# Last attention: two head pairs' scores in five full PSUM banks per row half instead of six

### What is the reference?

```python
Q, K, V = split_heads(x @ Wq), split_heads(x @ Wk), split_heads(x @ Wv)   # [16, 16, 512, 8]
Q, K = _rope(Q), _rope(K)
scores = jnp.einsum('bhqd,bhkd->bhqk', Q, K) / jnp.sqrt(jnp.float32(d_k))
causal = jnp.tril(jnp.ones((S, S), dtype=bool))
scores = jnp.where(causal[None, None], scores, -jnp.inf)
attn = jax.nn.softmax(scores, axis=-1)
out = jnp.einsum('bhqk,bhkd->bhqd', attn, V)
return out.transpose(0, 2, 1, 3).reshape(B, S, D) @ Wo
```

### Which lines change?

For the causal attention without a bias, a pair's tiles become 512, 384+128 and 256 wide; the 256-wide tiles of the two pairs share one bank. A group then has five units of 512 columns per row half where it had six tiles. The mask product is issued once per bank and half of the mask; where a bank holds two diagonal blocks, its moving operand is the mask read twice (broadcast) and its output the two blocks at a stride. The two first PV pieces both come in the second step, MT stays after the second, OT after the fourth, and what came after the sixth (WO, BT, RA, RB) comes after the fifth. VectorE's division by the sums comes right after their reciprocal and no longer one step later. VectorE's maxima keep their number and widths; the low part of the shift stays behind the maxima of the third step.

```diff
+    packed = causal and bias is None
+    if packed:
+        tiles = [[(0, 512, 0, 0)], [(0, 384, 1, 128), (384, 128, 3, 384)], [(0, 256, 2, 256)]]
+        s_tiles = [[(0, 512, 3)], [(0, 128, 0), (128, 384, 2)], [(0, 256, 1)]]
+        pv_pieces = [[], [(0, 0, 256), (0, 256, 512)], [(1, 128, 512)], [(2, 256, 512)], [(3, 384, 512)]]
+        misc_at = dict(MT=1, OT=3, WO=4, BT=4, RA=4, RB=4)
+    elif causal:
         tiles = [[(0, 512, 0, 0)], [(0, 384, 1, 128)], [(0, 256, 2, 256), (256, 128, 3, 384)]]
...
+    if packed:
+        units = [((0, 0),), ((0, 1),), ((0, 2), (1, 2)), ((1, 0),), ((1, 1),)]
+    else:
+        units = [((pair, i),) for pair in range(2) for i in range(NTILE)]
+    UNITS = len(units)
     RING = 3
-    USES_OF_GROUP = 4 * NTILE
+    DIVIDED = misc_at["OT"] + (0 if packed else 1)
+    USES_OF_GROUP = 2 * UNITS
...
-                for at, width, c in s_tiles[i]:
-                    mm = pe.matmul(s_ps[:, slot, at:at + width], s_q[rows, g % 2, pair, c * P:(c + 1) * P],
-                                   s_k[rows, g % 2, pair, 0:width], start=True, stop=True)
+                for pair, i, base in in_bank(u):
+                    for at, width, c in s_tiles[i]:
+                        mm = pe.matmul(s_ps[:, slot, base + at:base + at + width],
+                                       s_q[rows, g % 2, pair, c * P:(c + 1) * P],
+                                       s_k[rows, g % 2, pair, 0:width], start=True, stop=True)
...
-                                       start=True, stop=not masked and not parts)
+                                       start=piece == 0 or not packed, stop=not packed and not parts)
...
-                    for k in range(2 if masked else 0):
-                        for r in heads:
-                            rows = slice(HALF * r, HALF * r + HALF)
-                            mm = pe.matmul(out[r][:, 0:P], w["ident16"][rows, k], w["mask_t"][rows, k],
-                                           start=False, stop=(k == 1))
-                            if last and k == 1:
-                                mm.then_inc(t_mm, 1)
+                for k in range(2 if packed else 0):
+                    diagonals = [at for _, at, _, _, _ in pieces]
+                    for r in heads:
+                        rows = slice(HALF * r, HALF * r + HALF)
+                        onto, over = bank_of[r][:, 0:P], w["mask_t"][rows, k]
+                        if len(diagonals) == 2:
+                            onto = bank_of[r].rearrange("p (m t) -> p m t", t=P)[:, 0:diagonals[1] // P + 1:diagonals[1] // P]
+                            over = over.unsqueeze(1).to_broadcast([HALF, 2, P])
+                        mm = pe.matmul(onto, w["ident16"][rows, k], over, start=False, stop=(k == 1))
+                        if k == 1:
+                            mm.then_inc(t_mm, 1)
...
-                    tile = t_ps[:, bank(v, g, pair, i, r), 0:tile_width[i]]
+                    tile = t_ps[:, bank(v, g, at, r), 0:pairs * tile_width[i]]
+                    if pairs == 2:
+                        exps = probs[:, g % 2].rearrange("p (q r) t -> p q r t", r=2
+                                                         )[:, :, r, tile_at[i]:tile_at[i] + tile_width[i]]
+                        tile = tile.rearrange("p (q t) -> p q t", q=2)
...
-                    if at == misc_at["OT"] + 1 and g % 2 == 1 and started >= 3:
+                    if at == DIVIDED and g % 2 == 1 and started >= 3:
                         divide(b, g - 2) if g >= 2 else divide(b - 1, g + 2)
```

More of the change, by code:

```diff
@@ L1067, in attend @@
     AHEAD = 2
-    if causal:
+    packed = causal and bias is None
[5 more added lines that the diff above has]
+    elif causal:
         tiles = [[(0, 512, 0, 0)], [(0, 384, 1, 128)], [(0, 256, 2, 256), (256, 128, 3, 384)]]
         s_tiles = [[(0, 512, 3)], [(0, 128, 0), (128, 384, 2)], [(0, 256, 1)]]
-        pv_pieces = [None, (0, 0, 256), (0, 256, 512), (1, 128, 512), (2, 256, 512), (3, 384, 512)]
+        pv_pieces = [[], [(0, 0, 256)], [(0, 256, 512)], [(1, 128, 512)], [(2, 256, 512)], [(3, 384, 512)]]
         misc_at = dict(MT=1, OT=3, WO=5, BT=5, RA=5, RB=5)
@@ L1075, in attend @@
         s_tiles = [[(0, T, c)] for c in range(4)]
-        pv_pieces = [None, (0, 0, 512)] + [(c, at, at + 256) for c in range(1, 4) for at in (0, 256)]
+        pv_pieces = [[], [(0, 0, 512)]] + [[(c, at, at + 256)] for c in range(1, 4) for at in (0, 256)]
         misc_at = dict(MT=1, OT=3, WO=6, BT=7, RA=6, RB=6)
@@ L1088, in attend @@
     BY_DVE, BY_POOL, LATE = set(), set(), None
-    EXP_ORDER = list(itertools.product(range(2), range(NTILE)))
+    EXP_ORDER = [unit[0] for unit in units]
     if bias is not None:
@@ L1104, in attend, with bank, in_bank @@
     TURNS = [(0, 1)] if causal else [(0,), (1,)]
-    def bank(v, g, pair, i, r):
-        return (USES_OF_GROUP * (4 * v + g) + 2 * NTILE * pair + 2 * i + r) % RING
+    def bank(v, g, u, r):
+        return (USES_OF_GROUP * (4 * v + g) + 2 * u + r) % RING
+    def in_bank(u):
+        return [(pair, i, tile_width[i] * k) for k, (pair, i) in enumerate(units[u])]
     with core.phase() as ph:
@@ L1333, in _, with scores_s, t_bank_free @@
             pe.wait_ge(zeroed, 4)
-            def scores_s(b, v, k, pair, i, r):
+            def scores_s(b, v, k, u, r):
                 bb, g = spread(b, k)
-                if pair == 0 and i == 0 and r == 0:
+                if u == 0 and r == 0:
                     pe.wait_ge(s_loaded[g % 2], 64 * (2 * bb + g // 2) + 64)
-                pe.wait_ge(s_read, USES_OF_GROUP * (4 * bb + g) + 2 * NTILE * pair + 2 * i + r + 1)
-                slot = bank(v + k // 4, g, pair, i, r)
+                pe.wait_ge(s_read, USES_OF_GROUP * (4 * bb + g) + 2 * u + r + 1)
+                slot = bank(v + k // 4, g, u, r)
                 rows = slice(HALF * r, HALF * r + ROWS)
-                for at, width, c in s_tiles[i]:
-                    mm = pe.matmul(s_ps[:, slot, at:at + width], s_q[rows, g % 2, pair, c * P:(c + 1) * P],
-                                   s_k[rows, g % 2, pair, 0:width], start=True, stop=True)
+                for pair, i, base in in_bank(u):
[3 more added lines that the diff above has]
+                                       s_k[rows, g % 2, pair, 0:width], start=True, stop=True)
                 mm.then_inc(s_mm, 1)
-            def t_bank_free(b, g, pair, i, r):
-                back = 2 * NTILE * pair + 2 * i + r - RING
+            def t_bank_free(b, g, u, r):
+                back = 2 * u + r - RING
                 group = 4 * b + g
@@ L1354, in t_bank_free @@
                     back, group = back + USES_OF_GROUP, group - 1
-                pair_was, i_was, r_was = back // (2 * NTILE), back % (2 * NTILE) // 2, back % 2
+                (pair_was, i_was), r_was = units[back // 2][0], back % 2
                 if (pair_was, i_was) in BY_DVE:
@@ L1361, in t_bank_free, with scores_t @@
                     pe.wait_ge(expd, exp_no(group, pair_was, i_was, r_was))
-            def scores_t(b, v, g, pair, i, heads):
-                if pair == 0 and i == 0 and 0 in heads:
+            def scores_t(b, v, g, u, heads):
+                if u == 0 and 0 in heads:
                     pe.wait_ge(t_loaded[g % 2], 96 * (2 * b + g // 2) + 96)
-                banks = [bank(v, g, pair, i, r) for r in range(2)]
                 for r in heads:
[L1368 to L1373, removed]
+                    t_bank_free(b, g, u, r)
+                bank_of = [t_ps[:, bank(v, g, u, r), :] for r in range(2)]
+                (pair, i), last = units[u][0], len(units[u]) * len(tiles[units[u][0][1]]) - 1
+                parts = 3 if bias is not None and (pair, i) not in BY_DVE | BY_POOL else 0
+                pieces = [(pair, base + at, width, c, first)
+                          for pair, i, base in in_bank(u) for at, width, c, first in tiles[i]]
+                for piece, (pair, at, width, c, first) in enumerate(pieces):
+                    out = [bank_of[r][:, at:at + width] for r in range(2)]
                     for r in heads:
@@ L1377, in scores_t @@
                                        t_q[rows, g % 2, pair, first:first + width],
-                                       start=True, stop=not masked and not parts)
-                        if last and not masked and not parts:
+                                       start=piece == 0 or not packed, stop=not packed and not parts)
+                        if piece == last and not packed and not parts:
                             mm.then_inc(t_mm, 1)
@@ L1388, in scores_t @@
                                                start=False, stop=done)
-                                if last and done:
+                                if piece == last and done:
                                     mm.then_inc(t_mm, 1)
-                    for k in range(2 if masked else 0):
-                        for r in heads:
-                            rows = slice(HALF * r, HALF * r + HALF)
```

(56 more changed lines are left out.)

### What does the profiler show before the change?

One profiled execution on the slowest core, in us unless ns is written; L12 is line 12 of the kernel. 1 busy time (PEld: TensorE's weight loads), 2 busy tenths in 40 slices (PEclk: granted clock), 3 DMA queues, 4 the chain that ended last, 5 costly groups with the idle time before them and its releaser, 6 DMA issues. The chain is left out here.

```text
span 4735.1 us, 90789 instructions
## 1 busy us (share of the span) xinstructions
PE 3965.9 (84%) x29059; PEld 1981.8 (42%) x29060; DVE 3240.4 (68%) x7580; ACT 2953.4 (62%) x6013; POOL 2373.1 (50%) x2953
## 2 busy tenths in 40 slices
PE   7489999889577777778899999969976888887797
PEld 4144444553222222236323322229953333333796
DVE  3388888448799999974399988861146877775113
ACT  7388888767666666656767777753323655555332
POOL 3166666211799988941304444444536154455452
PEclk9699999999899999999989999989988998988898
DMA  7633333005200010000733332326646333332566
GB/s 248 170 89 84 89 83 90 17 0 195 80 29 28 28 39 32 28 0 2 255 86 84 84 88 80 86 63 211 212 158 228 102 91 94 92 90 69 187 213 198
DMA packets 500317, 485.90 MB, mean 103 GB/s; under 512 B 160195, under 2 KB 434756, under 8 KB 499809
## 3 DMA queue, kind: packets, MB, share of 16 engines
q1 hardware_dynamic: 481744, 443.29, 31.3%
q0 software_dynamic: 18160, 37.42, 2.2%
HBM read 321.07 MB, written 159.42 MB: 101 GB/s over the span
## 5 line engine op out<-in xcount | busy, mean ns | idle before, releaser
L1623 ACT ACTIVATE p_probs<-p_t_ps 128x512 f32<-128x512 f32 (+1 forms) x2048 | 1030.1, 559 | 500.5 <-PE p_t_ps L1394 182.9
L1413 PE MATMUL p_o_ps<-p_probs,p_v_st 128*32 128x256 f32 (+3 forms) x8704 | 746.7, 417 | 1.4 <-ACT p_probs L1608 1.0
L1376 PE MATMUL p_t_ps<-p_t_q,p_t_k 50*128 50x512 bf16 (+3 forms) x3072 | 571.1, 341 | 168.9 <-ACT p_probs L1623 98.1
L1719 DVE TENSOR_REDUCE p_row_max<-p_s_ps 128x1 f32<-128x512 f32 x1024 | 633.5, 678 | 85.4 <-PE p_s_ps L1343 65.2
L1343 PE MATMUL p_s_ps<-p_s_k,p_s_q 48*128 48x512 bf16 (+3 forms) x3072 | 639.1, 343 | 47.2 <-DVE p_row_max L1716 27.4
L2420 POOL TENSOR_TENSOR p_dbx<-p_dtx,p_b_sb 128x512 f32<-128x512 f32 x512 | 635.5, 1273 | 42.7 <-DVE p_state L2469 39.9
L2469 DVE TENSOR_TENSOR_SCAN p_state<-p_da,p_dbx 128x1024 f32<-128x1024 f32 x256 | 583.7, 2280 | 21.3 <-issue 18.4
L1716 DVE CUSTOM_DVE_ANT_0 p_tried<-p_s_ps,c_mask_row 128x512 bf16<-128x512 f32 (+3 forms) x1024 | 444.6, 486 | 153.0 <-PE p_s_ps L1343 99.9
L1716 DVE CUSTOM_DVE_ANT_0 p_tried<-p_s_ps,p_s_bias 128x512 bf16<-128x512 f32 (+3 forms) x1024 | 440.6, 481 | 128.6 <-PE p_s_ps L1343 126.4
L1279 POOL TENSOR_TENSOR p_probs<-p_probs,xn 128x384 f32<-128x384 f32 (+1 forms) x384 | 408.9, 1093 | 162.0 <-ACT p_probs L1621 161.8
L2242 PE MATMUL p_y_ps<-p_prod,c_ident 128*128 128x512 f32 x1024 | 484.2, 594 | 3.4 <-DVE p_gated L2486 3.4
(11 more groups left out here) (308 smaller groups left out, 7228.4 us busy)
## 6 DMA issues: line engine op xcount, KB each, us to landing
p_wb<-in_w SPq DMA_DIRECT2D x142, 512.0 KB
p_s_q<-stack_q SPq DMA_DIRECT2D x384, 96.0 KB
p_s_k<-stack_k SPq DMA_DIRECT2D x384, 96.0 KB
p_t_q<-stack_q SPq DMA_DIRECT2D x384, 96.0 KB
p_t_k<-stack_k SPq DMA_DIRECT2D x384, 96.0 KB
mamba_inputs<-p_out SPq DMA_DIRECT2D x16, 1536.0 KB, 5.6
p_raw<-routed_rows SPq DMA_DIRECT2D x142, 130.0 KB
stack_q<-p_parts SPq DMA_DIRECT2D x48, 384.0 KB
```

Source lines behind the costliest of these rows:

```text
L1376: mm = pe.matmul(out[r], t_k[rows, g % 2, pair, c * P:(c + 1) * P], t_q[rows, g % 2, pair, first:first + width], start=True, stop=not mask ...
L1413: mm = pe.matmul(o_ps[32 * j:32 * j + 32, at:to], v_st[:, g % 2, c, j, :], probs[:, g % 2, j, place[c] + at - first:place[c] + to - first] ...
L1623: act.activation(exps, tile, ACT.Exp, scale=scale).then_inc(expd, 1)
L1719: read = dve.tensor_reduce(found, scores, X, ALU.max)
```

### How long did it take before?

| what | value |
|---|---|
| whole span: PE / DVE / ACT / POOL busy | 84% / 68% / 62% / 50% |
| L1394 mask products on PE, inside this attention, 4050 to 4350 us | x868, 59.7 us busy, 228 ns mean |
| 40 us from 4140: PE / DVE / ACT / POOL busy | 33.60 / 29.00 / 22.66 / 19.80 us |
| 40 us from 4180: PE / DVE / ACT / POOL busy | 32.58 / 28.21 / 22.75 / 21.20 us |
| granted TensorE clock, every 40 us from 4060 to 4340 | 0.87 |
| ACT waiting for "remote", 4050 to 4350 us | 49.6 us in 14 waits, longest 4.4 |
| first T of a group (50x512 on PE) starts at | 4207.22, 4215.98, 4225.74, 4237.56, 4251.60 us |

### Faster or slower?

The kernel needs nearly the same time, 0.4% more.

The changed kernel takes 4761.67 us (median of 10 runs, 4750.94 to 4770.17) against 4741.64 us of the kernel before (10 runs, 4733.56 to 4747.38): ratio 1.004, 95% interval 1.003 to 1.0051. It is slower by 0.4%. The profiled execution has a span of 4766.7 us where it was 4735.1 us, and the 31.6 us more lie in the last attention: from the first T of its first group to that of its last but one, 62 groups on, it takes 701.6 us where it took 668.1 us.

What follows compares the result with a forecast made beforehand. TensorE's program order was taken to set the pace. Per sequence 4 x 0.15 + 2 x 0.39 less 0.25, about 1.1 us, taken as 0.8, times 16 about 12 us off 4739: 4727 us, range 4702 to 4749.

Steps and rivals of the forecast that it cites:

- this chain: Shift's store and load for the next group: store about 1.25 us later, next T free at about 9.0 us.
- estimate of 1.7 us for the load: Shift's load, from its issue until it lands before the next group's T: about 1.7 us.
- The wait of 0.56 us behind the first step: TensorE's wait for the first exp, behind the first, unaccompanied step of a group: 0.56 us, claimed to stay.
- overruns the shortest group, 8.76 us, by about 0.25, and the others hardly: Next T free at about 9.0 us, held against the shortest group of 8.76 us: about 0.25 us over.
- The penalty: Loss from the shift's chain overrunning the shortest group: 0.25 us taken off the gain of a sequence.
- The gain side: TensorE's savings per sequence: 4 x 0.15 us for products and start-up, 2 x 0.39 us for the division.
- The part for fewer mask products: TensorE, 12 of 32 mask products dropped per group: with one step's start-up, 0.15 us per group saved.
- The part for the division: VectorE's earlier division takes away TensorE's 0.39 us wait in two of four groups: 0.2 us per group.
- The forecast's other side: Shift lands a further 0.7 us late, bounding three groups of four: 4761 us; slower by over 0.3%, chance 0.17.

### Why was the prediction wrong?

**The main cause.** The changed kernel is slower because a transfer that fed the next group's first product came to lie on the path. VectorE turns the maxima of the next group of heads into a "shift" in two parts, high and low; it is stored to DRAM and loaded again for that group's first score product (T). In VectorE's order the change put four 256-wide maxima instead of two in front of the low part, and in TensorE's order both first products with the values (PV) in front of the scores that these maxima read. So the store left 5.96 us into a group instead of 4.69, and TensorE waited 54.3 us in the attention for the load, where it had waited 2.0. With VectorE's low part moved ahead of those maxima, and nothing else, the changed kernel took 4708.84 us instead of 4761.67, and this wait fell to 4.0 us. The kernel before, with only its store held back to 6.23 us, took 4762.85 us instead of 4741.59.

**What held.** The prediction named this chain as what stood against the gain, put the store 1.25 us later (measured 1.27) and the next T at about 9.0 us into the group (measured 9.0 to 9.1 where nothing else disturbed). Its estimate of 1.7 us for the load, for which it named no row, came out too: 1.81 us from issue to T. The wait of 0.56 us behind the first step stayed, as forecast.

**The step that failed** is the comparison that followed: the chain "overruns the shortest group, 8.76 us, by about 0.25, and the others hardly". It held the new chain against the group lengths of the kernel before, though the same change shortens and shifts the groups. Without the chain on the path the packed order needs 7.86 us (first group of a sequence), about 8.5 (third) and 8.83 (fourth), where the kernel before had 11.6, 8.7 and 9.8 on the average from the fourth sequence on. The first group is the largest part of the error, and shortening alone does not explain it: its 11.6 us held a stall of some 3.4 us, under which a late load hides, and in the packed order that stall falls into the second group (17.0 us long and not 14.0). Against 9.1 us all three are too short, so the chain bounded three groups of four and ate the whole gain. The penalty was put at 0.25 us a sequence, 4 us in all. Measured between the two packed kernels, with and without the chain on the path, it is 4761.67 - 4708.84 = 53 us, 3.3 us a sequence.

**What made the penalty larger than the plain overrun.** The overrun in three groups, from 7.86, 8.5 and 8.83 to 9.1 us, is 1.24 + 0.6 + 0.27 = 2.1 us. TensorE's clock accounts for more. Timeline of PE in the changed kernel behind one of the waits, and the busy times of two stretches of it (PE, PEld, DVE, ACT, POOL, then granted clock, DMA share and GB/s):

```profile
4198.73 0.39 PE L1395 MATMUL p_t_ps<-p_t_q,p_t_k 50*128 50x512 bf16 x2 [1.72 <-DMA p_t_q<-shifts]
...
4200.01 0.61 PE L1395 MATMUL p_t_ps<-p_t_q,p_t_k 50*128 50x384 bf16 x4 [0.56 <-ACT p_probs L1650]
...
4201.40 1.93 PE L1436 MATMUL p_o_ps<-p_probs,p_v_st 128*32 128x256 f32 x16
4203.27 0.29 PE L1451 MATMUL p_misc<-c_ident,p_row_max 128*16 128x128 f32 x1
```

```profile
4200.00:4203.30 3.30, 3.29 (x29) 1.39 (x29) 2.42 (x12) 1.93 (x4) 0.68 (x2) 0.50 0.69 198
4203.50:4209.00 5.50, 5.37 (x69) 2.96 (x68) 4.74 (x23) 3.53 (x8) 0.16 (x2) 1.00 0.01 3
```

The granted clock falls to 0.50, the 1.2 GHz level, 1.2 us behind the wait of 1.72 us and stays there until 4203.3 us: the 16 PV products take 1.93 us instead of 1.07, the transpose of the maxima comes 4.54 us into the group instead of 3.05, the store at 7.46 instead of 5.96, and the group lasts 10.64 us instead of 9.1. The next group's T follows at 4209.37 us without a wait: TensorE's own slowed work and the delayed chain end together. Not every wait is followed by such a fall: behind the one of 1.32 us before the T at 3714.69 the clock stays at 1.00. The Trainium skill, TensorE: Matmul & The Clock Gate, section "HAM oscillation — how this bites in real kernels", describes a DMA wait in every tile that makes the next tile start at the lower clock each time; here the trace agrees behind the wait of 1.72 us (0.50) and not behind that of 1.32.

In the changed kernel the transpose came later than 4 us in 24 of 63 groups; in the kernel before it did in 2, in the packed one with the low part early in 15. The whole attention can be split by TensorE's busy time, in the changed kernel (first row) and with the low part early (second row), nearly the same products in both:

```profile
3700.00:4372.00 672.00, 535.92 (x5905) 246.06 (x5901) 470.48 (x2108) 373.73 (x845) 285.51 (x622) 0.86 0.33 88
3700.00:4311.00 611.00, 501.57 (x5881) 236.72 (x5878) 475.54 (x2101) 371.09 (x844) 284.76 (x622) 0.91 0.36 97
```

Of the 61 us between these two profiled executions, 34 are TensorE busy for longer (535.92 against 501.57) at a mean granted clock of 0.86 instead of 0.91, and 27 are TensorE standing still for longer (136.1 against 109.4). So by estimate more than half of the penalty is the clock, and the rest plain wait.

**The gain side** was right in kind and too small. It was put at 0.15 us a group for fewer products and one step less, and 0.39 us in two groups of four for the earlier division, 1.4 us a sequence or 22 us. With the chain out of the way in both orders it measured 4744.21 - 4708.84 = 35 us.

The part for fewer mask products was worth next to nothing: with 32 of them a group instead of 20 the ratio to before was 0.9927 against 0.9936, and undisturbed groups were 0.01 to 0.02 us longer. The prediction had priced four of them at 0.28 us, the time until the last ends; as they overlap with what follows, the next operation starts 0.12 us after the first (4216.20 to 4216.32 us in the kernel before).

The part for the division was about right: it was put at 16 x 2 x 0.39 = 12 us, and the waits for it fell from 11.6 to 1.3 us. What the prediction did not see is that with five steps the division has to come early. In the packed kernel with the low part early, the division put back one step gave a ratio of 1.0141 instead of 0.9936, by estimate 0.0205 x 4741 = 97 us: its wait became 1.69 us, followed by the lower clock.

The rest of the gain is not more overlap. Between the kernel before and the packed one with the low part early, TensorE's idle time in the attention did not fall (102.8 us of 640, 109.4 of 611); its busy time did, from 537.17 to 501.57 us, at the same mean granted clock of 0.91. What the waits for the exp and the division lost, the waits put down to "issue" gained (7.7 to 63.9 us). Which part of the packing shortens it was not tried.

**The forecast's other side.** The prediction's strongest way to a slower kernel was this chain, bounding three groups of four, at 4761 us; the measured time is 4761.67 us. That the chain bounds three groups was right. That the number agrees is luck: it came from a load landing 0.7 us later, 34 us lost and 12 gained, where the load took 1.81 us against 1.7 and the runs show 53 us lost and 35 gained.

**Open.** TensorE, VectorE and ScalarE stand still together for some us at the end of the first group of a sequence or in the second, while GpSimd scatters rows, before and after: from 4234.2 to 4236.5 us in the kernel before none of the three runs anything, while GpSimd is busy for 1.50 us. In the kernel before this shows as waits of ScalarE for "remote", in the packed kernels with the low part early as 63.9 us of TensorE waiting on "issue", longest 7.2. What stops them was not tried. The stalls did not decide the outcome: the packed kernel that has them in this size is the faster one.

### What carries over to other kernels?

When a change shortens a loop's body, hold every chain that crosses its turns (a store and load for the next turn, a division behind a transpose) against the new length, not the one in the old profile: slack read from the old groups is gone with the time that is saved, and slack that a stall gave is gone where the stall moves. When steps are merged, look at what stood between them in the order of a side engine; an instruction of 0.27 us that stood behind 0.7 us of other work ended up behind 1.4 us of it and cost 53 us, and moving it up turned 0.4% slower into 0.6% faster. A wait of TensorE costs more than its length if the clock falls behind it.

### What was not expected of the hardware?

- Waits of TensorE of 1.69 us (with the division late) and 1.72 us (changed kernel) between busy stretches were followed by a granted clock of 0.50, for over three us in the case read above. Waits of 1.32 and 0.56 us in the changed kernel (before the T at 3714.69 and at 3715.97 us) were not: the same 16 PV products that took 1.93 us at the lower clock took 1.07 us there.
- Two mask blocks in one product with a broadcast operand cost as much as two products: the next operation started 0.22 us after the first of four 64x256 products (3716.19 to 3716.41) and 0.12 us after the first of four 64x128 ones (4216.20 to 4216.32 in the kernel before).
- A store of 8 KB and the load behind it took 1.35 us from issue to issue and 1.81 us more until the consumer ran, 3.16 us in all, for transfers of a few KB; the 1.35 us are the same in the kernel before. In other groups of the changed kernel the first part was longer, as 1.83 us at 4215.32.
